# Sandwich of attention, scan and feed-forward layers on 8 cores: one exponential per local-attention block, scan decay in PSUM, padded query stacks, inverse roots on GpSimd

**Profiler page.** The page is one execution under the profiler, slowest core; times in us unless marked ns, Lnnn a source line. Parts: engine busy times, 40 slices in busy tenths (PEclk is TensorE's granted clock), DMA queues, the critical chain, the costliest instruction groups (busy, mean ns, idle before and its releaser), DMA issues.

```text
span 302.4 us, 4824 instructions; the slowest of 8 cores (295.8 to 302.4 us)
## 1 busy us (share of the span) xinstructions
PE 234.3 (77%) x1778; PEld 148.8 (49%) x1778; DVE 204.0 (67%) x480; ACT 171.2 (57%) x427; POOL 57.7 (19%) x56
## 2 busy tenths in 40 slices
PE   0754848798747763799899999959879988878992
PEld 0422625586536552432234544635757655556761
DVE  3699999999673767389941246867843594963354
ACT  3564633562343463200044797698498498699782
POOL 2033372431600000000000004404500071540000
PEclk9965796877676599555555999999999999999998
DMA  7986000000000004860000000012000020020001
GB/s 144 208 271 234 1 2 0 0 0 0 3 0 0 0 0 134 171 115 0 7 2 7 2 3 0 20 34 60 15 1 3 0 52 2 0 67 7 3 0 35
DMA packets 9831, 12.12 MB, mean 40 GB/s; under 512 B 1025, under 2 KB 8266, under 8 KB 9674
## 3 DMA queue, kind: packets, MB, share of 16 engines
q1 hardware_dynamic: 9808, 11.82, 15.8%
HBM read 8.09 MB, written 1.88 MB: 33 GB/s over the span
## 4 chain that ended last, share of the span: by engine, by line
DVE 34%; PE 33%; ACT 18%; issue 6%; DMA 5%; SPq 2%; POOL 0%; DVEq 0%; ACTq 0%; POOLq 0%
DVE area L1195 9%; ACT area L1628 7%; DVE neg_max L1302 4%; PE psum L793 4%; PE psum L530 4%; PE psum L736 3%; PE psum L776 3%; PE psum L827 3%; DMA staged_rows<-in_rows 3%; ACT L1430 2%; DMA query_stack<-split_scratch 2%; DVE area L1349 2%; ACT area L1637 1%; PE psum L922 1%; DVE area L1350 1%
## 5 line engine op out<-in xcount | busy, mean ns | idle before, releaser
L530 PE MATMUL psum<-cst,area 128*128 128x128 f32 x198 | 32.7, 295 | 18.6 <-DVE area L1120 6.4
L1708 POOL TENSOR_TENSOR area<-area 128x512 f32<-128x512 f32 x8 | 10.2, 1271 | 156.3 <-DVE area L1350 156.3
L530 PEld LDWEIGHTS psum<-cst,area 128*128 128x128 f32 x198 | 22.6, 147 | 29.5 <-ACT area L1628 8.0
L1575 ACT ACTIVATE area<-psum 128x1024 f32<-128x1024 f32 (+1 forms) x24 | 20.4, 880 | 16.3 <-PE psum L736 11.1
L1628 ACT ACTIVATE area<-psum,lmax,invn 128x128 f32<-128x128 f32 x64 | 28.5, 468 | 1.6 <-DVE lmax L1366 1.6
L1702 POOL TENSOR_TENSOR area<-area 128x512 f32<-128x512 f32 x16 | 21.3, 1336 | 40.5 <-DVE area L1195 19.2
L622 PE MATMUL psum<-area,cst 128*128 128x256 f32 x64 | 22.7, 492 | 7.7 <-DVE area L1203 7.7
L1302 DVE TENSOR_REDUCE neg_max<-psum 128x2 f32<-128x768 f32 (+3 forms) x22 | 23.6, 1120 | 5.5 <-PE psum L736 5.2
L1504 ACT ACTIVATE area<-area,colp 128x256 f32<-128x256 f32 x32 | 15.7, 504 | 17.7 <-DVE area L1195 15.7
L736 PE MATMUL psum<-bcst 128*128 128x128 bf16 x128 | 23.5, 281 | 0.0
L622 PEld LDWEIGHTS psum<-area,cst 128*128 128x128 f32 x64 | 14.8, 249 | 12.8 <-DVE area L1203 10.4
(11 more groups left out here) (237 smaller groups left out, 543.5 us busy)
## 6 DMA issues: line engine op xcount, KB each, us to landing
wts<-in_wts SPq DMA_DIRECT2D x1, 3114.0 KB, 12.6
l_vals_moved<-l_vals SPq DMA_DIRECT2D x14, 128.0 KB, 2.3
staged_tab<-in_tab SPq DMA_DIRECT2D x1, 768.0 KB, 10.9
split_scratch<-area SPq DMA_DIRECT2D x4, 192.0 KB, 2.2
key_stack<-split_scratch SPq DMA_DIRECT2D x4, 192.0 KB, 3.8
query_stack<-split_scratch SPq DMA_DIRECT2D x4, 192.0 KB, 5.1
staged_ints<-in_ints SPq DMA_DIRECT2D x1, 576.0 KB, 12.3
split_scratch<-area SPq DMA_DIRECT2D x4, 128.0 KB, 2.0
```

The costliest lines, as they stand in the source:

```text
L530: ins = nc.tensor.transpose(ps[:, j * 128:(j + 1) * 128], src[:, j * 128:(j + 1) * 128], ident)
L1575: fn(head_probs(g, jk).rearrange("p i e n -> p e i n"), ps, ACT.Exp).then_inc(sem("exps"), 1)
```

**Starting point.**

| what | value |
|---|---|
| times of 3 runs | 302.4, 303.87, 305.35 us |
| span of the profiled execution, slowest core | 302.4 us |
| spans of the 8 cores | 295.8 to 302.4 us |
| TensorE / VectorE / ScalarE / GpSimd busy | 234.3 / 204.0 / 171.2 / 57.7 us |
| chain that ended last, by engine | VectorE 34%, TensorE 33%, ScalarE 18%, issue 6%, DMA 5% |
| chain, largest lines | scan L1195 9%, exponential L1628 7%, row maximum L1302 4%, head values L793 4% |
| ScalarE table loads | 15, of 1.28 us each; five of over 1 us on the chain |
| row scores and maxima, 126 to 160 us | TensorE busy 31.5 us at a granted clock of 0.50, VectorE 24.9 us |
| inverse root of the norms on ScalarE (L1455, L1456) | 16 of each, 296 and 203 ns |

**Reference program.**

```python
x = L0_attn_x                                   # 512 tokens, width 128
x = x + ln(L0_attn(ln(x)))    # gated attention behind a state-space scan:
    def step(h, inp):                           # 16 states per channel
        dA = jnp.exp(dt_t[..., None] * A)
        h = dA * h + (dt_t * u_t)[..., None] * B_t[:, None, :]
        y = jnp.einsum('bdn,bn->bd', h, C_t)
x = x + ln(L0_ffn(ln(x)))     # silu(x wg) * (x wu), 384 hidden
x = x + ln(L1_attn(ln(x)))    # 16 heads of 8, causal softmax
x = x + ln(L1_ffn(ln(x)))     # 2 layers, each: 8 heads of 64, l2norm of q and k,
    # rotation, local attention of windows of 64 tokens (each sees the one before)
    sim = jnp.einsum('bhwid,bhwjd->bhwij', bq, bk)
    attn = jax.nn.softmax(jnp.where(mask, -big, sim), axis=-1)
    # then layernorm, gelu feed-forward
def ln(x): return (x - mean) / sqrt(var + 1e-05)
```

**Change tried.** The decays of the scan are written to two PSUM banks that a small product (`da_room`) claims, instead of three SBUF areas; GpSimd adds each pair's two products (`h_pair`), so that `y_sum` has one product per pair instead of two. The stacks of queries get a copy for either row group with zeros elsewhere, so that both kinds of scores contract over all 128 rows. The layer norms' and the l2 norms' inverse roots are powers on GpSimd instead of logarithm and exponential on ScalarE. In local attention GpSimd scales the queries ahead of the scores (`q_rot`), one reduction finds all 8 negated maxima, TensorE adds them in two bf16 parts to the scores in PSUM (`l_shift`), one exponential covers the block, and a column of ones beside each head's values gives the row sums. The halves no longer share a block of values, and `scaled_w1` moves from VectorE to ScalarE. The engines' orders and PSUM banks are written anew (not shown).

```diff
+    n += [("PE", "da_room")]
     for m in range(STATES // 2):
         n += [("PE", "b_spread", m), ("ACT", "b_rows", m), ("POOL", "dbu", m), ("ACT", "da", 2 * m), ("ACT", "da", 2 * m + 1),
-              ("DVE", "scan", 2 * m), ("DVE", "scan", 2 * m + 1), ("PE", "c_spread", m), ("DVE", "hc", m), ("PE", "y_sum", m)]
+              ("DVE", "scan", 2 * m), ("DVE", "scan", 2 * m + 1), ("PE", "c_spread", m), ("DVE", "hc", m), ("POOL", "h_pair", m), ("PE", "y_sum", m)]
...
+        def decayed(n):
+
+            return psum[:, bank[half[0], "da_room", ()] + n // 2 % 2, n % 2 * HALF:(n % 2 + 1) * HALF]
...
-        query_stack = sb("query_stack", [P, PAIRS, SEQ], BF16)
+        query_stack = sb("query_stack", [P, PAIRS, 2, SEQ], BF16)
...
-        l_vals = sb("l_vals", [P, BLOCKS, INNER])
-        l_vals_moved = sb("l_vals_moved", [P, BLOCKS, INNER])
+        l_vals = sb("l_vals", [P, BLOCKS + 1, LHEADS * (LDIM + 1)])
+        l_vals_moved = sb("l_vals_moved", [P, BLOCKS, LHEADS * (LDIM + 1)])
...
+                def da_room():
+
+                    prepared("fetched", "bcst")
+                    ps = take("da_room", freed_by=[all_of("scan", [(n,) for n in range(STATES)])], banks=2)
+                    full(mm(ps[:, 0:2], identb, identb[:, 0:2], start=True, stop=True))
+
                 def y_sum(m):
                     prepared("fetched", "cst")
-                    pe.wait_ge(*at("hc", m))
+                    pe.wait_ge(*at("h_pair", m))
                     if m == 0:
                         prepared("skip")
                         take("y_sum", 0, freed_by=[at("mx")])
                         mm(place("y_sum", 0)[:, 0:HALF], skip[:, :], A(XRT), start=True, stop=False)
-                    for i in range(2):
-                        ins = mm(place("y_sum", m)[:, 0:HALF], ident, A(S6_H[m % 2] + i), start=False, stop=(m == STATES // 2 - 1 and i == 1))
-                    full(ins)
+                    full(mm(place("y_sum", m)[:, 0:HALF], ident, A(S6_H[m % 2]), start=False, stop=(m == STATES // 2 - 1)))
...
-                            b, r = e * 512 + a * keys, slice(e * 64, e * 64 + STACK)
-                            mm(ps[:, b:b + keys], query_stack[r, p, q0:keys], key_stack[r, p, 0:keys], start=True, stop=False)
+                            b = e * 512 + a * keys
+                            mm(ps[:, b:b + keys], query_stack[:, p, e, q0:keys], key_stack[:, p, 0:keys], start=True, stop=False)
...
-                            b, r = e * 512 + a * w, slice(e * 64, e * 64 + STACK + PARTS)
-                            ins = mm(ps[:, b:b + w], key_stack[r, 2 * g + a, jk * 128:(jk + 1) * 128], query_stack[r, 2 * g + a, q1 - w:q1],
+                            b = e * 512 + a * w
+                            ins = mm(ps[:, b:b + w], key_stack[:, 2 * g + a, jk * 128:(jk + 1) * 128], query_stack[:, 2 * g + a, e, q1 - w:q1],
...
-                    pe.wait_ge(*at("qk_sum", l, j))
+                    pe.wait_ge(*at("q_rot", l, j))
...
+                def l_shift(l, j):
+
+                    pe.wait_ge(*at("l_max", l, j))
+                    a = bank[half[0], "l_shift", (l, j)]
+                    for e in range(2):
+                        for part in range(2):
+                            shift = own(lmax_parts)[:, j, part, 4 * e:4 * e + 4].unsqueeze(2).to_broadcast([P, 4, 128])
+                            ins = mm(blocks(psum[:, a + e, :]), identb, shift, start=False, stop=True, skip_group_check=True)
+                    full(ins)
+
                 def lp_turn(l, j, e):
-                    pe.wait_ge(*at("l_exp", l, j, e))
+                    pe.wait_ge(*at("l_exp", l, j))
...
-                        c, d = (e * 4 + g) * 128, slice(head * LDIM, (head + 1) * LDIM)
-                        mm(ps[0:64, d], pt[:, c:c + 64], l_vals_moved[:, block(j), d], start=True, stop=True)
-                        ins = mm(ps[64:128, d], pt[:, c + 64:c + 128], l_vals[:, block(j), d], start=True, stop=True)
+                        c, d = (e * 4 + g) * 128, slice(head * (LDIM + 1), (head + 1) * (LDIM + 1))
+                        o = slice(e * 512 + g * (LDIM + 1), e * 512 + (g + 1) * (LDIM + 1))
+                        mm(ps[0:64, o], pt[:, c:c + 64], l_vals_moved[:, block(j), d], start=True, stop=True)
+                        ins = mm(ps[64:128, o], pt[:, c + 64:c + 128], l_vals[:, kept(l, block(j)), d], start=True, stop=True)
...
-                    dve.wait_ge(*at("da", n))
+                    dve.wait_ge(*all_of("da", [(2 * m,), (2 * m + 1,)]))
                     dve.wait_ge(*at("dbu", m))
                     if m >= 2:
                         dve.wait_ge(*product("y_sum", m - 2))
                     if half[0]:
                         dve.wait_ge(*of_half(0, "hc", m))
                     start = last_states[:, n:n + 1] if half[0] else 0.0
-                    nc.vector.tensor_tensor_scan(A(S6_H[m % 2] + n % 2), A(S6_DA[n % 3]), A(S6_DBU[m % 2] + n % 2), start, ALU.mult, ALU.add).then_inc(sem("scan"), 1)
+                    nc.vector.tensor_tensor_scan(A(S6_H[m % 2] + n % 2), decayed(n), A(S6_DBU[m % 2] + n % 2), start, ALU.mult, ALU.add).then_inc(sem("scan"), 1)
...
-                def l_bias(l, j, e):
-                    ps = ready2("l_scores", l, j)[:, e * 512:(e + 1) * 512]
-                    m = own(lmax)[:, j, 4 * e:4 * e + 4]
-                    step(nc.vector.tensor_reduce(m, ps.rearrange("p (i n) -> p i n", n=128), AX.X, ALU.max, negate=True))
-                    settle()
-                    dve.wait_ge(*at("inv_norm", l, j))
-                    tt(m, m, own(invn)[:, j, 0, e:LHEADS:2], ALU.mult).then_inc(sem("l_bias"), 1)
+                    nc.vector.tensor_reduce(s, A(LSQ, 4).rearrange("p (t h d) -> p t h d", t=2, d=LDIM), AX.X, ALU.add).then_inc(sem("sum_sq"), 1)
+
+                def l_max(l, j):
+                    m, parts = own(lmax)[:, j, :], own(lmax_parts)[:, j]
+                    step(nc.vector.tensor_reduce(m, ready2("l_scores", l, j).rearrange("p (i n) -> p i n", n=128), AX.X, ALU.max, negate=True))
+                    settle()
+                    step(nc.vector.tensor_copy(parts[:, 0, :], m))
+                    settle()
+                    tt(parts[:, 1, :], m, parts[:, 0, :], ALU.subtract).then_inc(sem("l_max"), 1)
 
                 def lo(l, j):
 
-                    ps = ready("l_values", l, j)
+                    ps = ready2("l_values", l, j).rearrange("p (e n) -> p e n", e=2)[:, :, 0:4 * (LDIM + 1)].rearrange("p e (g d) -> p e g d", d=LDIM + 1)
                     if j:
                         dve.wait_ge(*product("lo_turn", l, j - 1))
-                    s = own(lsum)[:, j, :]
-                    step(nc.vector.reciprocal(s, s))
-                    settle()
-                    inv = s.rearrange("p (e g) -> p g e", e=2).unsqueeze(3).to_broadcast([P, 4, 2, LDIM])
-                    tt(A(LO, 2).rearrange("p (g e d) -> p g e d", e=2, d=LDIM), ps.rearrange("p (g e d) -> p g e d", e=2, d=LDIM), inv, ALU.mult).then_inc(sem("lo"), 1)
+                    s = own(lsum)[:, j, :].rearrange("p (e g) -> p e g", e=2)
+                    step(nc.vector.reciprocal(s, ps[:, :, :, LDIM]))
+                    settle()
+                    to = A(LO, 2).rearrange("p (g e d) -> p e g d", e=2, d=LDIM)
+                    for e in range(2):
+                        ins = tt(to[:, e], ps[:, e, :, 0:LDIM], s[:, e].unsqueeze(2).to_broadcast([P, 4, LDIM]), ALU.mult)
+                    ins.then_inc(sem("lo"), 1)
...
-                def ln_rstd(k):
-
+                def rms_factor():
                     table(LOG)
                     prepared("fetched", "cst")
-                    act.wait_ge(*at("ln_stats", k))
-                    r = own(rstd)[:, k, :]
-                    step(fn(r, own(mv)[:, k, :, 1], ACT.Ln, bias=const("eps")))
-                    fn(r, r, ACT.Exp, scale=-0.5).then_inc(sem("ln_rstd"), 1)
...
-                    if n >= 3:
-                        act.wait_ge(*at("scan", n - 3))
-                    fn(A(S6_DA[n % 3]), A(DT), ACT.Exp, scale=col("A_log", n)).then_inc(sem("da"), 1)
+                    act.wait_ge(*product("da_room"))
+                    m = n // 2
+                    if m >= 2:
+                        act.wait_ge(*all_of("scan", [(2 * m - 4,), (2 * m - 3,)]))
+                    fn(decayed(n), A(DT), ACT.Exp, scale=col("A_log", n)).then_inc(sem("da"), 1)
...
-                def inv_norm(l, j):
-
-                    table(LOG)
-                    act.wait_ge(*at("sum_sq", l, j))
-                    n = own(invn)[:, j, :, :]
-                    step(fn(n, own(ssq)[:, j, :, :], ACT.Ln))
-                    fn(n, n, ACT.Exp, scale=-0.5).then_inc(sem("inv_norm"), 1)
+                    if l:
+                        for moved in range(NJ):
+                            act.wait_ge(*landed(f"v_moved{l - 1}{moved}_", 2 if block(moved) else 1))
+                        act.wait_ge(*product("l_values", l - 1, j))
```

(113 more changed lines are left out.)

220 lines of the change are left out of this document (110 added, 110 removed).

**Effect.** Slower: a run takes 2.8% more time than it did.

The changed kernel takes 312.03 us (median of 4 runs, 310.67 to 313.05) beside 304.61 us for the kernel before on the same chip: ratio 1.0283, 95% interval 1.0211 to 1.0356. It is 2.8% slower; 281 us, faster, was forecast. In some executions the cores of a die run at a lower clock and take longer: all ratios leave these out, and so do the times of the kernel before that are given beside the experiments.

A forecast was written before the change was run, and what follows sets the result against it. Bounds: VectorE in the scan stretch, ScalarE and TensorE in local attention. Terms for scan, local attention, norms and padded scores: 303.9 - 9 - 7 - 4 - 2 = 282 us; forecast 281 us, range 268 to 294.

The forecast's parts named there:

- the one on the norms: Norms leave ScalarE: three table loads of 1.28 us leave the chain, powers on GpSimd cost about the same; 4 us gain.
- the right way to slower: Small GpSimd powers take 1 to 2 us each, twelve on the chain, shift products land whole, scans gain nothing: about 310 us.
- 12 us of shift products: Local attention: TensorE gains 8 x 4 products of 512 columns at 385 ns and would be busy 91 us.
- The layer norms: Part of the norms' 4 us: their roots leave ScalarE for GpSimd powers, and table loads leave the chain.
- Local attention, 7 us booked: Stretch 190 to 282 us: 64 exponentials become 8 wide ones, 34 us leave ScalarE, TensorE becomes the limit; 7 us gain.
- The queries' scaling: Local attention: scaling the queries on GpSimd, about 1.0 us, now stands before their turn.
- The scan, 9 us booked: Stretch 24 to 69 us: decay from PSUM brings scans near 0.61 us, 10 us less; GpSimd limits next, 9 us booked.
- The 16 heads, 2 us booked: Score products on all 128 rows: higher clock gives some 3 us, losing halves side by side may cost it; 2 us booked.

**Why the prediction was wrong.**

**The main cause.** Eight small powers on GpSimd, the inverse l2 norms of queries and keys (16 numbers per partition), take 2.92 us each and stand in the one row of GpSimd work that every block of local attention waits for: 8.05 us per block, and seven of the eight are on the chain that ended last. With that one operation replaced by a product of the same size (214 ns; the norm left out) and nothing else touched, the kernel took 293.34 us instead of 312.03, and 0.9634 of the kernel before instead of 1.0283. The loss of 2.8% is the powers' 18.7 us against a gain of the rest.

**The step that failed** is the one on the norms: that "the powers on GpSimd cost about what the two small ScalarE steps did", a gain of 4 us. ScalarE's steps took 296 and 203 ns for the layer norms, and 214 and 217 ns for the l2 norms. On GpSimd the power took 714 ns for 2 numbers per partition and 2916 ns for 16, with another 0.22 to 0.27 us ahead of it: 3.19 us in place of 0.43. Nothing in the trace before priced a power on GpSimd; its rows had sums and products alone. The prediction named the right way to slower, powers of 1 to 2 us on the chain and about 310 us, but gave it 7 in 100. That 310 us is near 312.03 is in part luck: it took twelve powers of 1 to 2 us on the chain, where seven of 2.92 and eleven of 0.71 us were, and it added 12 us of shift products that came to 8.8 us of TensorE. An operation without a row should have had a much larger share, and its worst price set against the engine's order: 8 blocks in series.

**The layer norms** were expected to gain with three table loads of 1.28 us that leave the chain. That came: ScalarE's loads fell from 15 to 10, and those on the chain from five to two. But the 16 powers cost: a product in their place brought 306.07 us, 6.0 us less. The loads' gain was not run by itself; by the chain it is 3.8 us.

**Local attention, 7 us booked.** The forecast was that ScalarE is relieved and TensorE, with 12 us of shift products more, becomes the limit. ScalarE's part held: 8 exponentials of 1.02 us for 64 with their reads. (The forecast set the 1.87 us of eight instructions on the chain against one wide exponential. They are four exponentials and four reads, for four heads, and a block has two such groups, so 3.7 us became 1.0.) The 32 shift products took 406 ns each against 385 booked, but they overlap, and TensorE was busy with them 8.8 us and not 12. What the forecast passed over was GpSimd: it had 24.75 us of work in 92 us there, and the change made each block wait for a serial row of it. The queries' scaling was counted as 1.0 us "before their turn", but the row is sums 2.5, root 3.2, keys 1.0, queries 1.0 us and the gaps between them. Free of the powers of the l2 norms, the stretch from the last head output to the last residual sum fell from 103.7 to 100.5 us: a gain of 3.2, not 7, with TensorE busy 93.7 of 102 us, the limit that was forecast. The granted clock is part of the loss too: where GpSimd held a block, from 241 to 255 us, TensorE was busy 10.62 of 14 us and its clock was 0.78, and over the whole stretch it was 0.96, against 1.00 without the l2 powers.

**The scan, 9 us booked.** The forecast was scans near 0.61 us with the decay read from PSUM, 10 us less. The mechanism was right, the size on the end was not. The scans came down to 674 and 731 ns on average, none above 749 where some had taken 1687, and their sum from 29.5 to 21.6 us. (The 0.61 us was the step from one scan to the next on the chain, which is shorter than a scan, as neighbours overlap. By that measure it came true: pairs of scans take 1.24 to 1.28 us of the chain.) But the stretch from the first scan to the last grew from 43.2 to 45.5 us, with VectorE busy 44.66 of 46.3 us (44.26 of 45.2 before). The new order put 11 us of VectorE's preparation of weights and tables into it, where 0.9 us had been, and GpSimd now held some of these steps in place of the scans. This one, on 128x384 numbers, took 0.35 us in the kernel before:

```profile
44.48 1.42 DVE L1108 TENSOR_SCALAR ffw<-staged_ints 128x384 f32<-128x384 int32 x1
```
```profile
44.09 1.58 POOL L1737 TENSOR_TENSOR area<-area 128x512 f32<-128x512 f32 x1
```

The scans also began 3.9 us later. Some came back after them: the last gating step began 2.0 us earlier than before on the slowest core, 0.5 us by the medians of the eight cores. At the first row maximum nothing clear of the differences between cores was left: 0.2 us earlier on the slowest core, 0.6 us later by the medians. No run undid the order alone.

**The start, not foreseen.** GpSimd's zeroing of the padded stacks (5.3 us) held VectorE's second normalisation for 5.32 us where it takes 0.6, and the first scan moved from 23.8 to 27.7 us. With the fills moved behind the scan, the scans began 3.1 us earlier, but the total was 311.11 us, the same within the intervals: the fills then held two other VectorE steps of 0.29 and 0.35 us for 3.4 us, and of the 2 us that were left at the first row maximum by the medians of the cores the slowest core showed none.

**The 16 heads, 2 us booked.** The forecast was a higher clock from score products on all 128 rows. The granted clock through the row maxima was 0.87 against 0.50 before; no run undid the padding alone, so its cause is argued. The stretch from the first row maximum to the last head output went from 65.4 to 64.2 us in the changed kernel, and to 58.3 us without the l2 powers (by the medians of the cores 64.9, 61.8 and 58.9): in the changed kernel TensorE's fixed order has the turned queries of the other half in front of this half's head values, so GpSimd's row held these too. How much of the 6 to 7 us is the clock and how much the order was not tried.

**The sum.** The terms added up to 282 us, and 281 was forecast. With both powers taken out, and these roots computed nowhere, the kernel took 288.20 us, 0.9516 of the kernel before. So the other terms together were right in direction and some 7 us too large, and the powers turned a gain of at most 4.8% into a loss of 2.8%.

**Where the root may stand.** Putting the l2 root back on ScalarE as logarithm and exponential, 0.43 us of work, brought only 308.22 us at first, 1.0122 of the kernel before: ScalarE, with a fixed order, stood idle 11.7 us ahead of the eight logarithms while finished products waited behind. With four of the eight placed two to four steps later the idle time was 3.3 us and the kernel took 298.58 us, 0.9831: 1.7% faster than the one before, with all of the computation in place.

**What to carry to other kernels.**

A small tile says nothing of its price when the operation is new on its engine: find a row of the same operation there, or give the case in which it is ten times a product a real chance. When work leaves a busy engine, add up the receiving engine's serial row for one unit of the loop (here 8.05 us per block) rather than its share of the span (39%). And a cheap step in a fixed engine order costs what the engine waits for its input: check its place in the idle column before you blame its engine.

**What the runs showed of the hardware.**

- A power on GpSimd: 714 ns for 128x2 and 2916 ns for 128x16, so by these two sizes (2916 - 714) / 14 = 157 ns for each further element of a partition (an estimate); a product of the same sizes took 193 and 214 ns.
- Fills on GpSimd held VectorE's scalar operations from SBUF to SBUF until they were done: two tiles of 0.3 us each took 5.32 us, to 11.86 us, beside fills that ended at 11.71 us. With the fills cut into pieces of 0.31 and 0.53 us, back to back, two steps of 0.29 and 0.35 us took 3.43 and 3.36 us, to 78.8 and 78.9 us, and the last piece ended at 78.7 us. Not every step is held: VectorE's steps with an input in PSUM kept to 0.41 us each beside the same pieces. The Trainium skill (GPSIMD Engine Reference, section Specifications) says that GpSimd's SBUF interfaces are shared with VectorE, with contention for VectorE instructions in a two-port mode or with two SBUF inputs. The rows agree that there is contention, for a fill too, which reads nothing; in which mode the held steps ran no row shows.
- Scans with their decay in PSUM kept to 657 to 749 ns beside busy GpSimd, where with two SBUF inputs they ran from 656 to 1687 ns; the same sentence of the Trainium skill's page agrees.
